# Attention's constants and cleared tiles made in the factor stage; 97-row weights loaded as 96 rows and one row

## The edit

The stage `factor` now holds attention's constant and padded tiles, in a context around both stages. Attention's constants are loaded on SyncE's queue behind the loads of `factor`; GpSimd does all fills, those that VectorE did too, behind its own four fills; VectorE makes the three small constants between the two loops of `factor`. `attend` loses this work and the waits for it. The weights of `qkv` and of the output projection, 97 rows each, are loaded by two transfers, of rows 0 to 95 and of row 96.

```diff
--- before.py
+++ after.py
@@ -595,7 +595,8 @@
 
         @block.sync
         def _(sp):
-            sp.dma_start(w[:], io["qkv_w"]).then_inc(w_in, 16)
+            sp.dma_start(w[0:C], io["qkv_w"][0:C]).then_inc(w_in, 16)
+            sp.dma_start(w[C:C + 1], io["qkv_w"][C:C + 1]).then_inc(w_in, 16)
             sp.dma_start(ident[:], io["ident"]).then_inc(w_in, 16)
 
             def load(i, b):
@@ -637,7 +638,7 @@
 
         @block.tensor
         def _(pe):
-            pe.wait_ge(w_in, 32)
+            pe.wait_ge(w_in, 48)
             pe.wait_ge(setup, 5)
 
             def turn_normed(i, b):
@@ -786,7 +787,49 @@
     }
 
 
-def factor(nc, scratch):
+HALF_ROWS = 64
+SUB = 5
+SLOTS = 12
+QN = 8 * SUB
+NQ = SLOTS // 2
+NPAD = NQ * QN
+HALF_N = N // 2
+ROWS_P = SLOTS * 2 * SUB
+GROUPS = 4
+PER_GROUP = H // GROUPS
+CONST_DMAS = 22
+
+
+def attention_tiles(nc, ctx):
+
+    def sb(name, *shape):
+        return ctx.enter_context(nc.sbuf_tensor("d_" + name, list(shape), F32))
+
+    def two(name, *shape):
+        return [sb(f"{name}{b}", *shape) for b in range(2)]
+
+    return {
+        "ident": sb("ident", 128, 128),
+        "out_w": sb("out_w", C + 1, 2, D),
+        "head_of": sb("head_of", C, HG),
+        "odd_of": sb("odd_of", C, 2),
+        "mix_raw": sb("mix_raw", 128, 2, H),
+        "mix_scale": sb("mix_scale", 128, 1),
+        "mix_here": sb("mix_here", 128, NS),
+        "mix_sum": sb("mix_sum", 128, H),
+        "mix_w": sb("mix_w", 128, HALF_ROWS),
+        "v": two("v", 128, 2, D),
+        "v32": two("v32", 128, 2, H, 2 * HD),
+        "rinv_wide": sb("rinv_wide", C, 4, 2, QUAD),
+        "q_on": two("q_on", 128, 3, NPAD),
+        "by_query": two("by_query", 128, SLOTS, 2 * N),
+        "prob": [two(f"prob{k}_", 128, 2, 256) for k in range(2)],
+        "o_inv": sb("o_inv", ROWS_P, 2, H),
+        "o_t": sb("o_t", C + 1, 2, NPAD),
+    }
+
+
+def factor(nc, io, scratch, held):
 
 
 
@@ -817,6 +860,8 @@
 
         gram_in, top_in, zeroed, diag_done, root_done, step_done, inv_done, stored = (sem(n) for n in (
             "gram_in", "top_in", "zeroed", "diag_done", "root_done", "step_done", "inv_done", "stored"))
+        const_in, raw_zeroed, cleared, padded, mix_ready = (sem(n) for n in (
+            "const_in", "raw_zeroed", "cleared", "padded", "mix_ready"))
         block = ctx.enter_context(nc.Block())
 
         def at(tile, row, column, rows, columns, by_row=HD, by_column=1):
@@ -836,6 +881,19 @@
         @block.sync
         def _(sp):
             load(sp, 0)
+            for name in ("ident", "head_of"):
+                sp.dma_start(held[name][:], io[name]).then_inc(const_in, 16)
+            for lo, hi in ((0, C), (C, C + 1)):
+                sp.dma_start(held["out_w"][lo:hi], io["out_w"][lo:hi]).then_inc(const_in, 16)
+            sp.wait_ge(raw_zeroed, 4)
+            for tile, name in ((held["mix_raw"], "mix"), (held["mix_scale"], "mix_scale"), (held["mix_here"], "mix_here")):
+                for s in range(2):
+                    for f in range(2):
+                        to, of = HALF_ROWS * s + SUB * HG * f, ROWS1 * f
+                        sp.dma_start(tile[to:to + SUB * HG], io[name][of:of + SUB * HG]).then_inc(const_in, 16)
+                    to = HALF_ROWS * s + SUB * H
+                    sp.dma_start(tile[to:to + 1], io[name][ONE_ROW:ONE_ROW + 1]).then_inc(const_in, 16)
+            sp.wait_ge(const_in, 16 * CONST_DMAS)
             sp.wait_ge(inv_done, 1)
             sp.dma_start(scratch["rinv"].rearrange("t b f c d -> (t b) (f c d)"),
                          out[:].rearrange("p h s -> p (h s)")).then_inc(stored, 16)
@@ -848,6 +906,25 @@
             pool.wait_ge(zeroed, 2)
             for tile in (low, low_inv):
                 nc.gpsimd.memset(view(tile[:, 0, 0:], [S, H], [HD + 1, HD]), 1.0).then_inc(zeroed, 1)
+            for name in ("mix_raw", "mix_scale", "mix_here", "mix_w"):
+                nc.gpsimd.memset(held[name][:], 0.0).then_inc(raw_zeroed, 1)
+            nc.gpsimd.memset(held["rinv_wide"][:], 0.0).then_inc(cleared, 1)
+            nc.gpsimd.memset(held["o_t"][:], 1.0).then_inc(cleared, 1)
+            nc.gpsimd.memset(held["o_inv"][:], 0.0).then_inc(cleared, 1)
+            for b in range(2):
+                nc.gpsimd.memset(held["v"][b][:], 0.0).then_inc(cleared, 1)
+                nc.gpsimd.memset(held["q_on"][b][:], 0.0).then_inc(cleared, 1)
+                for k in range(2):
+                    nc.gpsimd.memset(held["prob"][k][b][:], 0.0).then_inc(cleared, 1)
+                nc.gpsimd.memset(held["v32"][b][:], 0.0).then_inc(cleared, 1)
+                nc.gpsimd.memset(held["by_query"][b][:], 0.0).then_inc(cleared, 1)
+            pool.wait_ge(cleared, 15)
+            for b in range(2):
+                nc.gpsimd.memset(held["v32"][b][:, :, :, HD:HD + 1], 1.0).then_inc(padded, 1)
+                pool.wait_ge(padded, 3 * b + 1)
+                for n, rows in enumerate((32, 96)):
+                    nc.gpsimd.memset(held["by_query"][b][rows:rows + 32], 1.0).then_inc(padded, 1)
+                    pool.wait_ge(padded, 3 * b + n + 2)
 
         @block.scalar
         def _(act):
@@ -881,6 +958,16 @@
                 else:
                     nc.vector.tensor_tensor(rest, rest, at(prod, 0, 0, m, m), ALU.subtract).then_inc(diag_done, 1)
             dve.wait_ge(diag_done, 1)
+            dve.wait_ge(const_in, 16 * CONST_DMAS)
+            nc.vector.tensor_reduce(held["odd_of"][:], view(held["head_of"][:], [1, 2], [2, HG // 2]), AX_X, ALU.add)
+            mix_raw, mix_sum = held["mix_raw"], held["mix_sum"]
+            nc.vector.tensor_tensor(mix_sum[:], mix_raw[:, 0, :], mix_raw[:, 1, :], ALU.add).then_inc(mix_ready, 1)
+            dve.wait_ge(mix_ready, 1)
+            nc.vector.tensor_scalar(mix_sum[:], mix_sum[:], held["mix_scale"][:], -1.0, ALU.mult, ALU.mult)\
+              .then_inc(mix_ready, 1)
+            dve.wait_ge(mix_ready, 2)
+            nc.vector.tensor_tensor(view(held["mix_w"][:], [SUB, H], [1, SUB]), view(mix_sum[:], [1, H], [0, SUB]),
+                                    view(held["mix_here"][:], [0, H], [1, SUB]), ALU.mult).then_inc(mix_ready, 1)
             for j in range(HD - 1):
 
                 m = HD - 1 - j
@@ def attend
-def attend(nc, io, tokens, scratch):
+def attend(nc, io, tokens, scratch, held):
...
@@ in attend: tiles
-        ident = sb("ident", [128, 128])
...
+        ident, out_w, odd_of, mix_w, v, v32, rinv_wide, q_on, by_query, prob, o_inv, o_t = (held[name] for name in (
+            "ident", "out_w", "odd_of", "mix_w", "v", "v32", "rinv_wide", "q_on", "by_query", "prob", "o_inv", "o_t"))
...
@@ -1052,17 +1109,6 @@
 
         @block.sync
         def _(sp):
-            for tile, name in ((ident, "ident"), (out_w, "out_w"), (head_of, "head_of")):
-                sp.dma_start(tile[:], io[name]).then_inc(const_in, 16)
-            sp.wait_ge(zeroed, ZEROED)
-            for tile, name in ((mix_raw, "mix"), (mix_scale, "mix_scale"), (mix_here, "mix_here")):
-                for s in range(2):
-                    for f in range(2):
-                        to, of = HALF_ROWS * s + SUB * HG * f, ROWS1 * f
-                        sp.dma_start(tile[to:to + SUB * HG], io[name][of:of + SUB * HG]).then_inc(const_in, 16)
-                    to = HALF_ROWS * s + USED
-                    sp.dma_start(tile[to:to + 1], io[name][ONE_ROW:ONE_ROW + 1]).then_inc(const_in, 16)
-
             def load_qk(i, b):
                 g = 2 * i + b
                 sp.wait_ge(on_done, atleast0(g - 1))
@@ -1096,7 +1142,6 @@
 
             load_qk(0, 0)
             load_qk(0, 1)
-            sp.wait_ge(setup, SETUP)
             load_v(0, 0)
             load_qk(1, 0)
 
@@ -1122,21 +1167,6 @@
 
         @block.gpsimd
         def _(pool):
-            for tile in (mix_raw, mix_scale, mix_here, mix_w):
-                nc.gpsimd.memset(tile[:], 0.0).then_inc(zeroed, 1)
-            for b in range(2):
-                nc.gpsimd.memset(v[b][:], 0.0).then_inc(setup, 1)
-                nc.gpsimd.memset(v32[b][:], 0.0).then_inc(setup, 1)
-                nc.gpsimd.memset(by_query[b][:], 0.0).then_inc(setup, 1)
-                nc.gpsimd.memset(q_on[b][:], 0.0).then_inc(setup, 1)
-                for k in range(2):
-                    nc.gpsimd.memset(prob[k][b][:], 0.0).then_inc(setup, 1)
-            nc.gpsimd.memset(rinv_wide[:], 0.0).then_inc(setup, 1)
-            nc.gpsimd.memset(o_t[:], 1.0).then_inc(setup, 1)
-            pool.wait_ge(setup, SETUP)
-            pool.wait_ge(const_in, CONSTS)
-            pool.wait_ge(pads, PADS)
-
             def blocks(i, b):
                 g = 2 * i + b
                 pool.wait_ge(rinv_in[b], 32 * (i + 1))
@@ -1182,11 +1212,6 @@
 
         @block.tensor
         def _(pe):
-            pe.wait_ge(const_in, CONSTS)
-            pe.wait_ge(setup, SETUP)
-            pe.wait_ge(pads, PADS)
-            pe.wait_ge(mix_ready, 3)
-
             def on(i, b):
```

(40 more changed lines are left out.)

## What the kernel has to compute

```python
h = _L0_tok_ref(x, proj_w, proj_b, off_w, off_b, mod_w, mod_b, reg_w)   # deformable patches, 196 tokens of 192
h = jnp.concatenate([h, txt], axis=1)                                    # 228 tokens
h = h + _L0_attn_ref(_layernorm(h), ...)
h = h + _L0_ffn_ref(_layernorm(h), ...)                                  # fake-quantized weights and activations

# in _L0_attn_ref, 12 heads of 16:
qkv = (x @ qkv_w.T + qkv_b).reshape(Bs, Ns, 3, H, d).transpose(2, 0, 3, 1, 4)
q, k, v = (qkv[0], qkv[1], qkv[2])
qgr = jnp.linalg.qr(q, mode='reduced')[0]
kgr = jnp.linalg.qr(k, mode='reduced')[0]
dots = jnp.einsum('bhnd,bhmd->bhnm', qgr, kgr)
attn_g = dots * dots * grassman_scale
cat = jnp.concatenate([attn_g, attn_g], axis=1)
mixed = jnp.einsum('oc,bcnm->bonm', conv_w, cat) + conv_b[None, :, None, None]
attn = jax.nn.softmax(mixed, axis=-1)
out = jnp.einsum('bhnm,bhmd->bhnd', attn, v)
out = out.transpose(0, 2, 1, 3).reshape(Bs, Ns, C)
return out @ proj_w.T + proj_b
```

## Baseline

| what | value |
| --- | --- |
| median of the runs | 3111.05 us |
| the profiled execution | 3120.71 us, span 3118.2 us |
| TensorE busy | 2595.3 us (83%) |
| VectorE busy | 2311.6 us (74%) |
| ScalarE busy | 1920.6 us (62%) |
| GpSimd busy | 985.4 us (32%) |
| first load of `qkv` issued | 621.52 us from the span's start |
| first load of `factor` issued | 1033.69 us |
| first load of `attend` issued | 1198.72 us |

### One profiled run, no edit

One profiled execution on the slowest core, in us unless ns is written; L12 is line 12 of the kernel. 1 busy time (PEld: TensorE's weight loads), 2 busy tenths in 40 slices (PEclk: granted clock), 3 DMA queues, 4 the chain that ended last, 5 costly groups with the idle time before them and its releaser, 6 DMA issues. The chain is left out here.

```text
span 3118.2 us, 84868 instructions
## 1 busy us (share of the span) xinstructions
PE 2595.3 (83%) x28296; PEld 1531.6 (49%) x28296; DVE 2311.6 (74%) x4462; ACT 1920.6 (62%) x3844; POOL 985.4 (32%) x1739
## 2 busy tenths in 40 slices
PE   7888888579999100799999999999999995777776
PEld 3444444357777100455555555555555552544444
DVE  7999999834444595467777777777777775888887
ACT  5565656423333000578888888888888872777776
POOL 0000000000000002667767776777777770000000
PEclk9888889789999655699999999999999996989898
DMA  2222222134444501767777777777777761122221
GB/s 70 62 67 62 67 62 67 43 91 130 131 132 130 69 0 40 145 150 174 172 171 171 179 172 173 171 171 177 173 174 171 171 166 45 63 76 68 68 83 61
DMA packets 342563, 356.26 MB, mean 114 GB/s; under 512 B 191179, under 2 KB 274220, under 8 KB 342382
## 3 DMA queue, kind: packets, MB, share of 16 engines
q0 software_dynamic: 125920, 180.22, 25.8%
q1 hardware_dynamic: 176414, 164.15, 19.0%
q10 hardware_dynamic: 40176, 11.21, 1.6%
HBM read 114.51 MB, written 71.96 MB: 60 GB/s over the span
## 5 line engine op out<-in xcount | busy, mean ns | idle before, releaser
L1165 POOL DMA_DIRECT2D d_by_query<-d_by_head x1536 | 885.1, 585 | 388.2 <-PE d_mix_ps L1228 313.6
L1425 DVE TENSOR_REDUCE d_low<-d_mix_ps 128x2 f32<-128x456 f32 x768 | 450.5, 627 | 365.0 <-PE d_mix_ps L1228 364.6
L1357 ACT ACTIVATE d_prob<-d_mix_ps,d_low 128x228 f32<-128x228 f32 x1536 | 567.0, 452 | 149.7 <-DVE d_low L1425 137.2
L1435 DVE COPY d_prob_t<-d_turn_ps 128x480 f32<-128x480 f32 x768 | 465.0, 647 | 4.0 <-PE d_turn_ps L1242 3.9
L1228 PE MATMUL d_mix_ps<-d_by_query,d_mix_w 64*64 64x456 f32 x3072 | 413.9, 574 | 10.9 <-DMA d_by_query<-d_by_head 8.6
L1349 ACT ACTIVATE d_by_head<-d_dots_ps 120x1368 f32<-120x1368 f32 x256 | 335.9, 1312 | 112.1 <-PE d_dots_ps L1213 111.6
L1242 PEld LDWEIGHTS d_turn_ps<-d_ident,d_prob 60*128 60x128 f32 x6144 | 222.0, 139 | 283.5 <-issue 283.5
L1635 PE MATMUL e_hid_ps<-e_part,e_w1q 96*128 96x384 bf16 x1368 | 286.8, 356 | 84.2 <-DVE e_part L1788 84.2
L1213 PE MATMUL d_dots_ps<-d_k_on,d_q_on 16*120 16x228 f32 x3072 | 274.5, 385 | 9.0 <-issue 5.8
L1242 PE MATMUL d_turn_ps<-d_ident,d_prob 60*128 60x60 f32 x6144 | 273.5, 229 | 3.8 <-issue 3.0
L1200 PE MATMUL d_dots_ps<-d_qk_t,d_rinv_wide 32*32 32x228 f32 x3072 | 83.5, 371 | 211.7 <-DVE d_mix_w L1418 210.1
(11 more groups left out here) (168 smaller groups left out, 4289.5 us busy)
## 6 DMA issues: line engine op xcount, KB each, us to landing
d_by_query<-d_by_head POOLq DMA_DIRECT2D x1536, 106.9 KB, 4.9
s_qk_t<-b_qk_t SPq DMA_DIRECT2D x64, 342.0 KB, 3.0
d_qk_t<-s_qk_t SPq DMA_DIRECT2D x64, 342.0 KB, 3.3
a_window<-windows SPq DMA_DIRECT2D x49, 306.0 KB, 2.8
a_patch_t<-patches_t SPq DMA_DIRECT2D x49, 256.0 KB, 3.0
e_h<-s_h SPq DMA_DIRECT2D x38, 288.0 KB, 3.6
e_h_again<-s_h SPq DMA_DIRECT2D x38, 288.0 KB, 2.9
out<-e_res POOLq DMA_DIRECT2D x38, 288.0 KB, 3.2
```

Source lines behind the costliest of these rows:

```text
L1165: pool.dma_start(by_query[b][to:to + HG * (SUB - 1) + 1:HG], by_head[k][SLOTS * SUB * s:SLOTS * SUB * (s + 1), slot, :]).then_inc(relayed[ ...
L1357: last = nc.scalar.activation(prob[q % 2][s][:, c, 0:N], mix_ps[s][:, N * c:N * c + N], ACT.Exp, scale=-1.0, bias=low[q % 2][:, s, c:c + 1])
L1425: nc.vector.tensor_reduce(low[q % 2][:, s, :], mix_ps[s][:, 0:2 * N].rearrange("p (c n) -> p c n", c=2), AX_X, ALU.min).then_inc(lows_done, 1)
L1435: nc.vector.tensor_copy(prob_t[b][:, :, :, at:at + 4 * SUB], view(turn_ps[u][:], [4 * SUB * H, 2], [4 * SUB, H], [1, 4 * SUB]))\
```

## Forecast, written ahead of the run

The prediction took the change to act at two stage starts where TensorE stands still and nothing overlaps: 3111.05 - 15 (qkv) - 34.7 (attend) + 1 (factor) = 3062.4 us. It predicted 3062 us, between 3053 and 3077.

## Measured

New time over old: 0.9856, so faster.

The changed kernel takes 3067.77 us (median of 4 runs, 3064.1 to 3074.29), the kernel before 3110.48 us on the same chip (3109.38 to 3122.57). The ratio is 0.9856, with a 95% interval of 0.9827 to 0.9886, so the kernel is 42.7 us faster.

A forecast was written before the change was run, and what follows sets the result against it.

The forecast's parts named there:

- The start of qkv: Start of qkv: with 96 rows and one, tokens arrive about 5 us after the first issue instead of 20.5, gaining 15 us.
- That 96 rows would spread over all engines: qkv's weight load: split as 96 rows and one, it should use all 16 DMA engines, about 1.4 us for its bytes.
- The start of attention: Start of attend: first product needs only the first image's loads, 5.3 us instead of 40.05 us, gaining 34.7 us.
- the handover on GpSimd: Start of attend: GpSimd's widening and handover, under 1 us, after about 1.1 us of issuing and 3.2 us to landing.
- That the fills run beside VectorE's chain in factor for nothing: Factor: GpSimd's fills, some 35 us, run beside VectorE's chain of about 140 us and end long before it.
- the small operations that were forecast as 1 us: Factor: four small VectorE operations moved here add about 1 us to its chain.
- The feared opposite: Factor: fills hold VectorE, 24 us doubled; with no gain at either start, 3135 us; slower by over 0.5%: chance 0.01.
- That factor's own loads stay as they were: Factor: wait from first issue to VectorE's first operation, forecast difference 0; the constants' loads queue behind factor's own.
- That attention is unchanged after its first product: Attention after its first product: steady attention unchanged, forecast difference 0 to the end of the span.

## Afterwards

### Why the prediction was right, and what it missed

The main cause of the gain is that two starts of stages lost most of a wait in which TensorE stood still. At attention's start, where GpSimd and then VectorE filled tiles first, TensorE's first product comes 7.8 us after the stage's first issue instead of 40.05 us, and at qkv's start VectorE has the first image after 5.3 us instead of 20.5 us. Together this is 47.4 us; factor gave 4.6 us of it back, and the kernel got 42.7 us faster (3110.48 to 3067.77 us). The forecast was 3062 us, with 3053 to 3077 us around it.

- The start of qkv, forecast as a gain of 15 us because the 97-row load sits on one DMA engine: right in size, and the traces fit the reason. In the last three microseconds of the wait the 16 DMA engines were busy to a share of 0.07, about one of them, and moved 24 GB/s; with 96 rows and one row the share was 0.67 and the rate 177 GB/s. The wait fell by 15.2 us; with this split alone the kernel took 3094.32 us against 3107.92 us, 13.6 us less (ratio 0.9953, 0.9932 to 0.9975). With the same bytes as 89 and 8 rows the wait stayed at 19.6 us, so it is the number of rows and not the splitting that frees the queue. That 96 rows would spread over all engines was the author's estimate; the share of 0.67 fits it, and why they do where 97 and 89 rows do not, no run shows.
- The start of attention, forecast as 5.3 us after the change and a gain of 34.7 us: the mechanism was right, the size 2.5 us too large, since the start takes 7.8 us. The term that was mis-sized is the handover on GpSimd, forecast at under 1 us behind 4.3 us of issuing and landing. The second of the two loads of the first image's factors was issued 0.8 us after the stage's first issue and landed 2.9 us later, at about 3.7 us, but GpSimd began at 7.35 us and the product followed at 7.8 us, so the handover took about 4.1 us. The profile names no wait for it; two configuration instructions of GpSimd's sequencer stand 7.3 us ahead of its operation, but no run isolates them, so the cause stays open. With the constants loaded at attention's start again, and only the fills left in factor, the start took 13.1 us, so 27.0 of the 32.2 us came from moving the fills.
- That the fills run beside VectorE's chain in factor for nothing: right. The chain took 144.3 us to the store, against 143.5 us; VectorE has four instructions more in it (220 against 216) and is busy 0.65 us longer (136.69 against 136.04 us), the small operations that were forecast as 1 us. With all 34 us of fills pushed into this stretch it took 144.3 us again. The feared opposite, that GpSimd holds VectorE and doubles 24 us of a shared stretch, a figure that no row and no run gives, did not occur: 19.66 us of fills fell beside the chain, and the first products took 2.97 us in both kernels.
- That factor's own loads stay as they were was taken for granted, and this step failed. VectorE waited 20.6 us for the gram matrices, against 16.8 us. The new fills beside them were not to blame: held back until the loads had landed they left the wait at 20.5 us. It was the address. By the sizes of the tiles, those that now lie ahead of factor's moved the gram tile from byte 16512 of a partition to 89120, and thereby its 64-byte pieces 32 bytes off the multiples of 64. An unused tile of 32 bytes per partition brought the wait back to 16.9 us. The kernel took 3062.14 us with it, and 3065.26 us on the same chip without it and with the fills held, a difference within the scatter of the runs.
- That attention is unchanged after its first product: right in sum (1879.4 to 1877.4 us to the end), but more by luck than the forecast knew, since this stretch varies by more than the two misses together, as the last section tells.

The two misses, 3.8 us in factor and 2.5 us at attention's start, are 6.3 us, and the time came out 5.8 us above the forecast of 3062 us. That the two numbers are this close is luck: attention alone, from its first product to the next stage's first load of tokens, took between 1368.0 and 1390.3 us in traced kernels that issue the same work there.

### What to carry to other kernels

Look at the first load of every stage and at its row count. 97 rows, or 89 and 8, held all that was queued behind them, and VectorE waited about 20 us; cutting one row off the 97, so that 96 and one were loaded, freed 15 us. Look for a stage whose chain leaves an engine idle, for the fills and constants of the next one: here 34 us of GpSimd's fills beside VectorE's chain left it at 144.3 us, against 143.5 us before. Whoever puts tiles ahead of others also moves those: look where small pieces then begin, and try a padded layout where they begin off the multiples of 64 bytes, which cost 3.8 us here.

### What the runs showed of the hardware

**Where a 64-byte piece begins.** The loads of the gram matrices write 1024 pieces of 64 bytes each per transfer. With pieces on multiples of 64 bytes the wait for all 24 of them took 16.8 us (kernel before), 17.0 us (kernel before with qkv's weights as 96 rows and one, below called the split alone) and 16.9 us (changed kernel with the unused tile of 32 bytes, the padded one). With pieces 32 bytes off it took 20.6 us in the changed kernel, and with it altered in one thing each 20.9 us (qkv's weights in one piece again, the move alone), 20.5 us (fills held until the gram matrices had landed), 20.5 us (qkv's weights as 89 and 8 rows) and 20.6 us (constants loaded at attention's start again). One transfer landed after 5.0 us in the kernel before and the padded one, and after 6.2 us (SyncE's queue) and 6.3 us (ScalarE's) in the changed kernel. Only these two positions were tried, and why the second costs more, no run shows.

**TensorE's clock after a long rest.** Attention's first product to the first load of tokens of the stage behind it took 1384.0 us before and 1385.8 us after, but 1368.9 us with the move alone, 1368.0 us with the fills held, 1370.5 us with the constants at attention's start, 1374.0 us padded and 1390.3 us with 89 and 8 rows, where all of them issue the same work in this stretch. TensorE had been idle for 210 us ahead of it in the kernel before and for 182 us in the changed one. The granted clock is 0.50 of full speed in each, ahead of the product and in the first 40 us behind it. The windows of the changed kernel (span of the window; busy us and counts of PE, PEld, DVE, ACT and POOL; then granted clock, DMA share, GB/s):

```profile
1195.00:1235.00 40.00, 24.17 (x224) 13.76 (x224) 3.66 (x6) 16.05 (x20) 24.56 (x44) 0.50 0.58 128
1235.00:1275.00 40.00, 39.34 (x383) 19.23 (x384) 19.98 (x35) 23.08 (x44) 19.91 (x36) 0.50 0.44 114
1275.00:1315.00 40.00, 40.00 (x579) 22.95 (x574) 28.64 (x55) 31.17 (x64) 28.85 (x51) 0.96 0.66 158
```

The same windows of the kernel with the fills held, whose first product stands within 0.4 us of that:

```profile
1195.00:1235.00 40.00, 25.57 (x232) 13.88 (x224) 3.66 (x6) 17.26 (x21) 25.37 (x44) 0.50 0.55 134
1235.00:1275.00 40.00, 39.59 (x606) 21.93 (x602) 31.28 (x56) 32.74 (x68) 28.45 (x51) 0.97 0.68 161
1275.00:1315.00 40.00, 40.00 (x574) 23.28 (x564) 29.47 (x57) 32.12 (x64) 29.80 (x53) 1.00 0.76 175
```

With the fills held the granted clock goes from 0.50 to 0.97 about 40 us after the first product, in the changed kernel from 0.50 to 0.96 about 80 us after it, with the same work ahead of it. In the second 40 us TensorE gets through 383 instead of 606 products. The missing 223 are, at 40 us for 579 to 606 of them, about 15 us, which is most of the 17.8 us by which the two differ in attention. Of the traced kernels the changed one, the split alone and the one with 89 and 8 rows rose late (0.50 in the second 40 us of each); the kernel before rose early, but its clock was at 0.88 and 0.92 in the two 40 us behind, where the kernel with the fills held had 0.97 and 1.00. The change itself does not decide it: the kernel before and the split alone share one form of attention's start, and one rose early and the other late; the changed kernel and the move alone (0.96 in its second 40 us) share the other, and again one rose late and one early. Since each kernel was traced once, it is open whether a kernel's own timing does; the runs of one kernel spread by 5 us (padded) to 25 us (split alone), which fits a draw in each execution but does not show it. Differences of a few microseconds are therefore better read from the two ends of a stretch in the trace than from the total time.

**GpSimd at the start of a stage.** In the changed kernel GpSimd's first operation in attention begins 7.35 us after the stage's first issue, though the two loads that it needs had landed after about 3.7 us, and the profile puts its wait down to nothing ("issue"). In the four other kernels whose attention starts in the same way it began after 7.2 to 7.4 us, with the same "issue". With the constants loaded first in attention, the factors landed only about 12.3 us after the stage's first issue, and GpSimd began at 12.5 us, with the wait put down to the transfer. Two configuration instructions of GpSimd's sequencer stand ahead of the operation, at the stage's start (duration in ns, first and last start in us):

```profile
L1174 POOLq MODIFY_POOL_CONFIG  x2: 11/11/11, 1187.4 to 1187.4; - x2
```

All five kernels have them within 0.1 us of the stage's first issue, 7.2 to 7.4 us ahead of the operation. In the kernel before they came at 1214.0 us, behind GpSimd's fills and in the shade of VectorE's, 24 us ahead of it. From these 7.2 to 7.4 us the author's estimate is a preparation of about 7 us behind these instructions, whether data are there or not, which the fills would have hidden. No run isolated or moved it, so it stays open.
